# Second layer: three tiles of a round from on-chip columns, one weight loading per two halves in the first edge product, a one-hot of 96

**Profile.** One profiled execution on the slowest core, in us unless ns is written; L12 is line 12 of the kernel. 1 busy time (PEld: TensorE's weight loads), 2 busy tenths in 40 slices (PEclk: granted clock), 3 DMA queues, 4 the chain that ended last, 5 costly groups with the idle time before them and its releaser, 6 DMA issues.

```text
span 3736.2 us, 96524 instructions
## 1 busy us (share of the span) xinstructions
PE 2958.1 (79%) x16426; PEld 2451.2 (66%) x16427; DVE 1754.5 (47%) x14437; ACT 1779.9 (48%) x12222; POOL 2790.8 (75%) x3024
## 2 busy tenths in 40 slices
PE   6777666666676666666779899999888899899997
PEld 4444444444444444444579888888888888899996
DVE  3145555555555554555534444444444444444453
ACT  3145555555555555555554444444444444444442
POOL 7777777777777777777577777777777777777776
PEclk9888899889989998999665666666776656665566
DMA  5222222222222222222322222222222222222221
GB/s 128 55 53 57 55 56 55 57 56 55 57 55 57 56 55 56 56 56 54 105 59 51 52 53 54 52 51 52 56 52 52 51 56 52 51 52 55 52 56 42
DMA packets 193014, 213.33 MB, mean 57 GB/s; under 512 B 82956, under 2 KB 145828, under 8 KB 192748
## 3 DMA queue, kind: packets, MB, share of 16 engines
q0 software_dynamic: 93056, 143.12, 19.3%
q1 hardware_dynamic: 99692, 67.85, 6.5%
HBM read 201.03 MB, written 9.60 MB: 56 GB/s over the span
## 4 chain that ended last, share of the span: by engine, by line
POOL 51%; issue 21%; PE 16%; DVE 4%; DMA 2%; DVEq 2%; ACT 2%; POOLq 1%; ACTq 0%; SPq 0%
POOL g L696 51%; PE bank L835 4%; PE bank L824 4%; PE bank L846 4%; DVE xgT L468 2%; DMA g<-in_x_dram,idx 1%; ACT xgT L468 1%; DVEq L464 1%; PE bank L798 1%; DMA g<-x_rows,idx 1%; PE bank L790 1%; PE bank L780 1%; POOL shared_f L709 0%; PE bank L879 0%; PE bank L880 0%
## 5 line engine op out<-in xcount | busy, mean ns | idle before, releaser
L696 POOL DMA_INDIRECT g<-x_rows,idx x1472 | 1389.2, 944 | 451.7 <-issue 434.1
L696 POOL DMA_INDIRECT g<-in_x_dram,idx x1436 | 1356.6, 945 | 438.7 <-issue 432.0
L468 DVE COPY xgT<-spare 96x4 uint8 x12000 | 947.7, 193 | 760.9 <-issue 760.9
L468 ACT COPY xgT<-spare 96x4 uint8 x10768 | 1092.3, 189 | 347.3 <-issue 339.6
L846 PE MATMUL bank<-onehot,g 128*96 128x80 f32 x6272 | 807.0, 300 | 5.6 <-DVE aggA L1398 5.6
L846 PEld LDWEIGHTS bank<-onehot,g 128*96 128x96 f32 x6272 | 789.6, 217 | 6.5 <-issue 6.1
L835 PE MATMUL bank<-V_s,hT 97*128 97x96 f32 x3136 | 602.5, 368 | 143.0 <-DVE g L1416 142.2
L835 PEld LDWEIGHTS bank<-V_s,hT 97*128 97x128 f32 x3136 | 577.0, 280 | 184.3 <-issue 96.8
L798 PE MATMUL bank<-g,ident 128*128 128x384 f32 (+1 forms) x784 | 372.4, 560 | 375.2 <-DMA g<-in_x_dram,idx 372.0
L1164 ACT ACTIVATE hT<-bank,cols 96x512 f32<-96x512 f32 x392 | 266.7, 682 | 740.0 <-PE bank L824 739.6
L824 PE MATMUL bank<-eaT,V_pad 68*96 68x128 f32 x3136 | 557.4, 353 | 8.2 <-ACT eaT L1060 8.2
(11 more groups left out here) (113 smaller groups left out, 1291.2 us busy)
## 6 DMA issues: line engine op xcount, KB each, us to landing
gx<-in_x_dram SPq DMA_DIRECT2D x3344, 0.4 KB
gx<-x_rows SPq DMA_DIRECT2D x3072, 0.4 KB
ea<-in_edge_attr_dram SPq DMA_DIRECT2D x196, 128.0 KB
g<-x_rows,idx POOLq DMA_INDIRECT x1472
g<-in_x_dram,idx POOLq DMA_INDIRECT x1436
ea<-in_edge_attr_dram SPq DMA_DIRECT2D x196, 68.0 KB
shared<-in_x_dram SPq DMA_DIRECT2D x25, 187.5 KB
shared<-in_x_dram SPq DMA_DIRECT2D x12, 384.0 KB, 4.3
```

Source lines behind the costliest of these rows:

```text
L468: last = self.copy(xgT_bytes[:, to:to + 4], xT_bytes[:, ds(col, 4)])
L696: nc.gpsimd.indirect_dma_start(out=g[:, u, j * D:(j + 1) * D], out_offset=None, in_=table[:, :], in_offset=bass.IndirectOffsetOnAxis(ap=id ...
```

**Timings so far.**

| What | before |
|---|---|
| median of 3 runs | 3737.56 us |
| the profiled execution's own time | 3738.05 us |
| its span in the profile | 3736.2 us |
| TensorE matmul busy | 2958.1 us (79%) |
| GpSimd busy | 2790.8 us (75%) |
| ScalarE busy | 1779.9 us (48%) |
| VectorE busy | 1754.5 us (47%) |
| chain that ended last | GpSimd 51%, issue 21%, TensorE 16% |

**Reference program.**

```python
# first layer
msg = relu(x[src] + edge_attr_32 @ We + be)
aggr = segment_sum(msg, dst, N)
h = relu((x + aggr) @ W1 + b1) @ W2 + b2
x = layernorm(x + relu(batchnorm(h)))
# second layer, the one that the change is about
w = relu(edge_attr_17 @ W1.T + b1) @ W2.T + b2
msg = w * x[src]
agg = segment_sum(msg, dst, N)
x = layernorm(x + relu(x @ Ws.T + bs + agg @ Wn.T + bn))
```

**Modification.** In the second layer a third tile of each round (the last tile of block 3) is no longer gathered, from round 1 on: its 128 columns are copied by VectorE and ScalarE too. So each of them copies 160 columns a round in place of 96, in two parts per block. The third tile is turned by TensorE with the edge features of another block, kept in a new tile gz, and joined from there. The first edge product loads one weight and streams both halves of the block (256 columns) behind it, so it has 4 loadings and 4 matmuls a block in the program in place of 8 and 8 of 128 columns; the second edge product then waits for both halves of the hidden units. The one-hot is 96 wide in the second layer, 80 in the first.

```diff
--- before.py
+++ after.py
@@ -65,7 +65,8 @@
     RING = 4
     ROUNDS = BLOCKS // RING
     assert ROUNDS * RING == BLOCKS
-    WINDOW = 80
+    WINDOW = (80, 96)
+    WIDEST = max(WINDOW)
...
     COL_FROM = (5, 1)
-    COL_SLOT = (1, 3)
+    PAIR_SLOT, THIRD_SLOT = 3, 1
     COL_LEAD = (-COL_FROM[0], ROUNDS - COL_FROM[0] - COL_FROM[1])
     THIRD_U = 3
-    SHORT = ((COL_U, ROW_U, THIRD_U), (COL_U, ROW_U))
+    SHORT = (COL_U, ROW_U, THIRD_U)
 
 
     DVE_FIRST = {0: ((2, 0, 20), (2, 20, 20)), 1: ((0, 0, 24), (0, 24, 20)),
                  2: ((0, 44, 24), (0, 68, 20)), 3: ((0, 88, 20), (0, 108, 20))}
     ACT_FIRST = {3: ((1, 76, 20), (1, 96, 12)), 0: ((1, 108, 20), (2, 40, 16)),
                  1: ((2, 56, 20), (2, 76, 16)), 2: ((2, 92, 20), (2, 112, 16))}
-    DVE_COLS = 24
-    ACT_COLS = 8
-    MIXED_COLS = 16
+    DVE_SECOND = {0: ((0, 0, 24), (0, 24, 20)), 1: ((0, 44, 24), (0, 68, 20)),
+                  2: ((0, 88, 20), (0, 108, 20)), 3: ((2, 0, 16), (2, 16, 16))}
+    ACT_SECOND = {0: ((1, 64, 20), (2, 112, 16)), 1: ((1, 84, 24), (1, 108, 20)),
+                  2: ((2, 32, 20), (2, 52, 20)), 3: ((2, 72, 20), (2, 92, 20))}
...
+        def cols_landed(layer, r):
+
+            return r + (layer * (ROUNDS - COL_FROM[0]) + 1 - COL_FROM[layer])
+
+        def pair_turned(r):
+
+            return r * RING + (BLOCKS + RING + PAIR_SLOT + 1)
+
+        def third_turned(r):
+
+            return (r + 1) * RING + (BLOCKS + RING + THIRD_SLOT + 1)
 
...
-                        for j in range(TILES - (columns and u in SHORT[layer])):
+                        for j in range(TILES - (columns and u in SHORT)):
...
-            def turn_edges(u, s, uses, F, columns=None):
-
-
-                pe.wait_ge(ea_in[u], uses * 16 + 16)
+            def turn_edges(u, s, uses, F, tiles=(), edges=True):
+
+
+                if edges:
+                    pe.wait_ge(ea_in[u], uses * 16 + 16)
                 pe.wait_ge(eaT_ready, s + RING)
                 rows = HALF * F
-                if columns is not None:
-                    pe.wait_ge(xg_dve, columns * RING + RING)
-                    pe.wait_ge(xg_act, columns * RING + RING)
-                    for n in range(2):
-                        nc.tensor.transpose(ps_xg[n], xgT[:, n, :], ident[0:D, 0:D])
-                for h in range(2):
-                    last = nc.tensor.transpose(ps_eaT[0:rows, h * P:(h + 1) * P],
-                                               ea[:, u, h * rows:(h + 1) * rows], ident[:, :])
+                for place, n, landed in tiles:
+                    for semaphore, value in landed:
+                        pe.wait_ge(semaphore, value)
+                    last = nc.tensor.transpose(ps_xg[place], xgT[:, n, :], ident[0:D, 0:D])
+                if edges:
+                    for h in range(2):
+                        last = nc.tensor.transpose(ps_eaT[0:rows, h * P:(h + 1) * P],
+                                                   ea[:, u, h * rows:(h + 1) * rows], ident[:, :])
                 last.then_inc(eaT_made, 1)
 
...
             def hidden(b, u, s):
 
                 pe.wait_ge(eaT_ready, s + (RING + 1))
+                for v in range(2):
+                    pe.wait_ge(hT_ready, b * 2 + (RING + v - 1))
+                    for n in range(2):
+                        last = nc.tensor.matmul(ps_h[v][0:D, n * 2 * P:(n + 1) * 2 * P], V1_pad[:, 2 * v + n, :],
+                                                eaT[0:HALF * F1, u % 2, 0:2 * P], start=True, stop=True)
+                    last.then_inc(h_made, 1)
+
+            def features1(b, u, s):
+
                 for h in range(2):
-                    pe.wait_ge(hT_ready, b * 2 + (RING + h - 1))
-                    for k in range(HALF):
-                        last = nc.tensor.matmul(ps_h[h][0:D, k * P:(k + 1) * P], V1_pad[:, k, :],
-                                                eaT[0:HALF * F1, u % 2, h * P:(h + 1) * P], start=True, stop=True)
-                    last.then_inc(h_made, 1)
-
-            def features1(b, u, s):
-
-                for h in range(2):
-                    pe.wait_ge(hT_ready, b * 2 + (RING + h + 1))
+                    pe.wait_ge(hT_ready, b * 2 + (RING + 2))
                     pe.wait_ge(joined, b * 2 + (RING + h - 1))
                     for k in range(HALF):
-                        j = h * HALF + k
-                        last = nc.tensor.matmul(ps_feat[h][:, k * D:(k + 1) * D], hT[:, u % 2, j * P:(j + 1) * P], V2_s[:, :],
+                        at_k = (2 * k + h) * P
+                        last = nc.tensor.matmul(ps_feat[h][:, k * D:(k + 1) * D], hT[:, u % 2, at_k:at_k + P], V2_s[:, :],
                                                 start=True, stop=True)
                     last.then_inc(feat_made, 1)
 
-            def aggregate(b, u, s, lo, hi, messages):
-
+            def aggregate(layer, b, u, lo, hi, messages):
+
+
+                wide, s = WINDOW[layer], b + layer * BLOCKS
 
                 def window(of):
                     for j in range(TILES):
                         if j % HALF == 0:
                             pe.wait_ge(messages, b * 2 + (RING + j // HALF + 1))
-                        last = nc.tensor.matmul(ps_agg[0:D, 0:WINDOW], g[:, u, j * D:(j + 1) * D], of[:, j, :],
+                        last = nc.tensor.matmul(ps_agg[0:D, 0:wide], g[:, u, j * D:(j + 1) * D], of[:, j, 0:wide],
                                                 start=(j == 0), stop=(j == TILES - 1))
                     return last
...
                     if n == ahead + 1:
-                        r = t + v // RING
-                        columns = v % RING == COL_SLOT[layer] and not (isinstance(r, int) and r < COL_FROM[layer])
-                        turn_edges(v % RING, s, r + layer * ROUNDS, F1, r + -COL_FROM[1] if columns else None)
-                    elif stages[ahead - n] is not None:
+                        tiles = ()
+                        if v % RING == PAIR_SLOT:
+                            r = t + v // RING
+                            if exists and not (isinstance(r, int) and r < COL_FROM[layer]):
+                                tiles = ((0, 0, ((first_cols_in, cols_landed(layer, r)),)), (1, 1, ((mixed_cols_in, cols_landed(layer, r)),)))
+                        if v % RING == THIRD_SLOT and v >= RING:
+                            r = t + (v // RING - 1)
+                            if not (isinstance(r, int) and r < COL_FROM[layer]):
+                                tiles = ((0, 2, ((third_cols_dve, cols_landed(layer, r)), (third_cols_act, cols_landed(layer, r)))),)
+                        if exists or tiles:
+                            turn_edges(v % RING, s if exists else BLOCKS - 1 + (v % RING) + layer * BLOCKS, t + (v // RING + layer * ROUNDS), F1, tiles, exists)
+                    elif exists and stages[ahead - n] is not None:
                         stages[ahead - n](t * RING + v, v % RING, s)
 
...
+            def take_pair(s, r):
+
+                act.wait_ge(eaT_made, s + (RING + 1))
+                act.wait_ge(gy_free, r + (1 - COL_FROM[1]))
+                act.sem_inc(act_waited, 1)
+                nc.scalar.copy(gy[:, :], ps_xg[0]).then_inc(gy_in, 1)
+                act.wait_ge(gx_free, column_round(1, r) + 1)
+                act.sem_inc(act_waited, 1)
+                nc.scalar.copy(gx[SP_ROWS[1]:P, :], ps_xg[1][SP_ROWS[1]:P, :]).then_inc(gx_in_cols, 1)
+
+            def take_third(s, r):
+
+                act.wait_ge(eaT_made, s + (RING + 1))
+                act.wait_ge(gz_free, r + (1 - COL_FROM[1]))
+                act.sem_inc(act_waited, 1)
+                nc.scalar.copy(gz[:, :], ps_xg[0]).then_inc(gz_in, 1)
 
...
-                    for h in range(2):
-                        act.wait_ge(h_made, b * 2 + (RING + h + 1))
-                        act.wait_ge(feat_made, s * 2 + (RING + h - 3))
-                        nc.scalar.activation(hT[0:D, u % 2, h * HALF * P:(h + 1) * HALF * P], ps_h[h][0:D, :], ACT.Relu,
+                    for v in range(2):
+                        act.wait_ge(h_made, b * 2 + (RING + v + 1))
+                        act.wait_ge(feat_made, s * 2 + (RING - 2))
+                        nc.scalar.activation(hT[0:D, u % 2, v * HALF * P:(v + 1) * HALF * P], ps_h[v][0:D, :], ACT.Relu,
                                              bias=c1_c).then_inc(hT_ready, 1)
...
                 def take_columns(t, u):
-                    if not (isinstance(t, int) and not COL_FROM[1] <= t + 1 < ROUNDS):
-                        if u == 0:
-                            act.wait_ge(eaT_made, columns_free(t + 1))
+                    for tile, first, count in ACT_SECOND[u]:
+                        r = t + (1 if u else tile == 1)
+                        if isinstance(r, int) and not COL_FROM[1] <= r < ROUNDS:
+                            continue
+                        if tile == 1 and u == 0:
```

(93 more changed lines are left out.)

37 lines of the change are left out of this document (15 added, 22 removed).

**Outcome.** Change in run time: -1.6%.

| What | before | after |
|---|---|---|
| median of 4 runs | 3738.39 us | 3679.22 us |
| lowest to highest | 3737.18 to 3739.90 us | 3678.01 to 3679.50 us |
| span of the profiled execution | 3736.2 us | 3677.4 us |
| granted clock over the span | 0.773 | 0.831 |
| gathers of the second layer | 1472 | 1424 |

The ratio is 0.984, 95% interval 0.9829 to 0.9852. It is 59.2 us less; the page of the profile gives the loss of 48 gathers.

What follows compares the result with a forecast made beforehand. It took the second layer to be bound by GpSimd issuing row gathers, 1.247 us each. 48 gathers fewer take 60 us off, 4 us are given back for stalls in chunk rounds: 3682 us, range 3670 to 3730.

Steps and rivals of the forecast that it cites:

- 48 x 1.247 = 60 us: GpSimd, second layer: one gather of 1.247 us fewer in each of 48 rounds, 60 us off the path that ends last.
- The 4 us that it gave back for rounds with chunk work: Allowance of 4 us added to the forecast time for stalls in rounds with chunk work.
- The copies lie off the path: VectorE, ScalarE: the added column copies lie beside GpSimd's path; VectorE, copying 160 columns a round, still waits about 1.7 us.
- 3.65 us less 1.31, 0.15 and 0.3 us: VectorE's gather wait, less 40 copies (5.1 us) over 24 (1.89 + 1.90), wider one-hot (0.15), shorter block (0.3).
- The estimate of 5.1 us for 40 copies: VectorE, per block: 40 copies in two parts, the second part's register loads hidden under the first's copies, 5.1 us.
- ScalarE's added copies: ScalarE: 64 copies more, some 1.5 us a block, on an engine busy less than half the time.
- TensorE's work hardly changes: TensorE: halved loadings of the first edge product save 0.2 us at most; 16 more aggregate columns cost at most 0.3 us.
- The way to the other side: TensorE's block, about 11 us against 9.05, catches up only at VectorE's pace: blocks some 9.5 us, about 3765 us; slower 0.17.

**Why the prediction was right, and what it missed.**

The main cause of the outcome is the 48 gathers taken off GpSimd. The prediction gave them 48 x 1.247 = 60 us; the measured gain is 59.2 us. The new first product and the wider window without the third tile left the time where it was (3737.4 us), and one gather fewer in each of 48 rounds beyond the change brought another 61.3 us (3617.9 us). The forecast of 3682 us against 3679.22 us held. The 4 us that it gave back for rounds with chunk work did not show: 60 us off 3738.39 us is 3678.5 us, 0.7 us below the measured time.

**"The copies lie off the path": right, with the slack mis-sized.** The prediction said that VectorE would keep about 1.7 us of its wait for gathers in a block (its own terms, 3.65 us less 1.31, 0.15 and 0.3 us, give 1.9). It kept 0.28 us a block (33.9 us over 122 blocks). The estimate of 5.1 us for 40 copies was near (5.51 us). What failed was the start: 3.65 us was one block's wait, while the mean before was (143.3 + 79.9 + 43.8) us over 118 blocks, 2.3 us. ScalarE's added copies were put at 1.5 us a block and took about 1.8, (484.8 + 139.1) us over 122 blocks after against (290.1 + 100.7) us over 117 before. None of this did harm: with nearly all copies of both engines left out the change took 3679.9 us.

**"TensorE's work hardly changes": right as to cost, wrong as to what it leads to.** At the lower clock the sum took 2.74 us with 80 columns and 2.77 with 96, the first product 3.65 and 3.62. The prediction priced the 16 columns more by the columns streamed (171 ns for 80, 228 for 128), at most 0.3 us a block; they cost a tenth of that, because the sum's 16 loadings already took 2.68 us with 80 columns behind them. The Trainium skill, in "TensorE: Matmul & The Clock Gate", section "LDWEIGHTS (loading the stationary operand)", says that a loading's time goes with its columns alone. This case's trace agrees where the loading is not held up, with 16 loadings of 96 columns in 2.68 us and 16 of 128 in 3.54; beside a stream of 128 columns, though, 16 loadings of 96 stretched over 3.43 us.

The prediction took the wider window for a small cost and nothing else. It was what made the gain safe. With the third tile and the product but the sum over 80 columns, the kernel took 3715.0 us (3697.0 to 3757.7); with the third tile and the window but the old product, 3679.4 us. With the one-hot built 96 wide and only 80 streamed it took 3737.5 us, and with 80 built and 96 streamed, 3678.4 us. In the kernels with the third tile, all its copies and 80 columns streamed, TensorE stayed at 1.2 GHz for 105 us or more on end at the longest; with 96, for 49 us at most.

**The way to the other side was a real one.** The prediction named it: a block costs TensorE more at the low clock than GpSimd leaves it, and with VectorE's slack gone it can't catch up; it gave 3765 us. The third tile alone, with the product and the window as before, took 3735.5 us and up to 3808.4: at clock 0.50, TensorE was busy for 39.9 of 40 us while GpSimd made 27 gathers in place of 33. A block cost it 9.8 to 10.6 us there, under the 11 us of the prediction, and 9.05 us were to be had. The low clock was not enough for it: with nearly all copies of VectorE and ScalarE left out, that same kernel took 3678.8 us, with the clock still at its lower level in 58% of the second layer, sampled in pieces of 3.5 us (69% with the copies). What the prediction lacked was any account of what decides the length of the low stretches; it gave the case a chance of 0.17 without seeing that one part of the diff decides it. That the time came out on the right side is in this part luck: it hung on the wider window, which the prediction counted as a cost of at most 0.3 us.

Of the rule for the clock: the Trainium skill, same page, section "What's actually happening", says that the array's clock is throttled by default and that activity releases the throttle. The traces agree that the clock lies at one of two levels. They do not agree with reading "activity" as the busy time of the profile: TensorE was busy for 40.00 of 40 us and stayed at 0.50.

What stays open is why 16 more columns in the sum shorten the low stretches. The product that streams 256 columns for one loading didn't shorten them (108.5 us on end, with 80 in the sum, against 105 without it). It is also not shown how much of the scatter between 3683 and 3808 us hangs on where in a round the clock falls.

**What to carry to other kernels.**

- When the path is a queue of equal instructions on one engine, taking some away is worth their number times their spacing, as long as the other engines follow; check that for the worst stretch of each, not for its mean.
- Where a matmul's time is that of its weight loading, more streamed columns can be nearly free (here 0.03 us for a sum of 16 matmuls), and they may do more than that: 16 more, even zeros, cut the time that TensorE spent at half clock. If TensorE is busy without a pause at 1.2 GHz while the time scatters, try wider operands before fewer.
- An engine that hardly ever waits for data (here VectorE, 0.28 us a block) may still have room: take one more piece off the path and look.

**What was not expected of the hardware.**

- A heavier instruction kept the engine's clock up: 96 columns in place of 80 in the sum took the granted clock over the whole execution from 0.75 to 0.78 (third tile and product, 10 runs, 3715.0 us) to 0.83 to 0.84 (4 runs, 3679.2 us), at 2.77 in place of 2.74 us for the sum of a block.
- The clock stayed at the lower level with TensorE busy for 149.97 of 150.5 us (third tile and product, built 96, summed 80, from 2063 us). It had dropped after a pause of the engine, such as 2.5 us of waiting for VectorE between two halves of the second product in the third tile's kernel without copies (at 2810.58 us; the half before took 1.13 us, this one 2.02). In the kernel after, each of the 22 falls between 2000 and 2400 us came shortly after TensorE had stood idle for over 1 us.
- Two things that were each harmless, a clock that is often low (3678.8 us without copies) and the copies of VectorE and ScalarE (3679.2 us with 96 columns), cost up to 129 us together (3808.4 us).
